# Adding the value and output biases inside the TensorE products in place of on the residual

**Profile.** How to read it: one execution, slowest core, us unless ns; L and a number is a source line. 1 busy time by engine, 2 the same in 40 slices (tenths; PEclk the granted TensorE clock), 3 DMA queues, 4 the chain that set the end, 5 groups by cost and what they waited for, 6 DMA issues and landing times.

```text
span 1295.8 us, 19185 instructions
## 1 busy us (share of the span) xinstructions
PE 1167.2 (90%) x6644; PEld 435.0 (34%) x6644; DVE 1072.5 (83%) x1968; ACT 945.0 (73%) x1593; POOL 463.5 (36%) x523
## 2 busy tenths in 40 slices
PE   4867589999999999999999999999999999969978
PEld 2322211444124432344224431344224431224224
DVE  6699779897898889887998879897898879984256
ACT  4588689676985779675985779765985769775833
POOL 3138566520553226530463226511463203120320
PEclk9969789999999999999999999999999999979989
DMA  8822130211202230102202221012202220001000
GB/s 301 233 80 66 37 95 17 50 43 56 66 17 50 58 104 20 42 22 61 90 18 49 50 74 58 21 29 66 98 17 50 50 66 1 1 0 66 1 1 33
DMA packets 36400, 73.09 MB, mean 56 GB/s; under 512 B 8656, under 2 KB 9040, under 8 KB 35792
## 3 DMA queue, kind: packets, MB, share of 16 engines
q1 hardware_dynamic: 36304, 71.87, 19.6%
HBM read 38.13 MB, written 8.39 MB: 36 GB/s over the span
## 4 chain that ended last, share of the span: by engine, by line
PE 50%; DVE 30%; ACT 8%; issue 5%; POOL 1%; SPq 1%; DMA 0%; POOLq 0%; DVEq 0%; ACTq 0%
DVE nmax L1042 8%; DVE stat L1052 6%; PE b_ps L1492 6%; PE b_ps L1522 6%; PE o_ps L1740 6%; PE z_ps L1546 6%; PE o_ps L1535 6%; PE a_ps L1516 4%; PE o_ps L1492 4%; DVE hmax L1254 3%; PE z_ps L1492 2%; PE z_ps L1740 2%; ACT region L844 2%; PE b_ps L1706 2%; ACT etile L812 2%
## 5 line engine op out<-in xcount | busy, mean ns | idle before, releaser
L812 ACT ACTIVATE etile<-a_ps,nmax 128x512 f32<-128x512 f32 x512 | 352.1, 702 | 87.9 <-DVE nmax L1042 86.7
L1042 DVE TENSOR_REDUCE nmax<-a_ps 128x1 f32<-128x512 f32 x512 | 345.4, 679 | 57.5 <-PE a_ps L1516 55.6
L844 ACT ACTIVATE region<-b_ps,inv2t 128x512 f32<-128x512 f32 x512 | 335.0, 704 | 46.8 <-PE b_ps L1522 43.0
L1052 DVE BATCH_NORM_STATS2 stat<-etile 128x6 f32<-128x512 f32 x492 | 335.3, 684 | 10.2 <-ACT etile L812 10.1
L1516 PE MATMUL a_ps<-kst,qst 96*128 96x512 f16 x512 | 196.3, 392 | 31.7 <-ACT etile L812 25.7
L1522 PE MATMUL b_ps<-qst,kst 97*128 97x512 f16 x512 | 193.8, 388 | 11.0 <-ACT region L986 5.6
L1535 PE MATMUL o_ps<-region,vbuf 128*32 128x512 f32 x1024 | 137.2, 607 | 15.0 <-DVE region L1080 8.7
L708 POOL TENSOR_TENSOR region<-region 128x512 f16<-128x512 f32 x64 | 76.6, 1198 | 193.7 <-ACT region L887 193.2
L1546 PE MATMUL z_ps<-region,ones 128*32 128x512 f32 x1024 | 136.4, 604 | 8.1 <-DVE region L1083 8.1
L1522 PEld LDWEIGHTS b_ps<-qst,kst 97*128 97x128 f16 x512 | 49.6, 97 | 251.0 <-ACT region L844 201.9
L616 POOL TENSOR_TENSOR region<-region 128x512 f32<-128x512 f32 x32 | 40.9, 1277 | 245.8 <-DVE region L1090 245.8
(11 more groups left out here) (325 smaller groups left out, 1997.9 us busy)
## 6 DMA issues: line engine op xcount, KB each, us to landing
kst<-region SPq DMA_DIRECT2D x96, 128.0 KB, 2.3
qst<-region SPq DMA_DIRECT2D x84, 128.0 KB, 2.3
xres<-in_x_dram SPq DMA_DIRECT2D x8, 1024.0 KB, 5.4
out_dram<-xres SPq DMA_DIRECT2D x32, 256.0 KB, 2.0
cin<-in_ctxT_dram SPq DMA_DIRECT2D x30, 256.0 KB, 2.9
cin<-in_x_dram SPq DMA_DIRECT2D x28, 256.0 KB, 2.6
kst<-in_f1T_dram SPq DMA_DIRECT2D x2, 1024.0 KB, 9.8
qst<-in_f2T_dram SPq DMA_DIRECT2D x2, 1024.0 KB, 9.3
```

The costliest lines, as they stand in the source:

```text
L812: nc.scalar.activation(etile[:, k % E_SLOTS, :], a_ps[k % A_BANKS][:, :], ACT.Exp, bias=nmax[:, slot_of(n), t:t + 1], scale=1.0, accum_out ...
L844: nc.scalar.activation(probs[:, (s + 1) % 2, g, :], b_ps[g % 2][:, :], ACT.Exp, scale=inv2t[:, slot:slot + 1]).then_inc(b_exp, 1)
L1042: vec.tensor_reduce(nmax[:, slot_of(k // T), k % T:k % T + 1], a_ps[k % A_BANKS][:, :], AX.X, ALU.max, negate=True).then_inc(a_max, 1)
L1052: vec.bn_stats(stat[:, slot_of(k // T) * T + k % T, :], etile[:, k % E_SLOTS, :]).then_inc(a_stat, covered)
```

**Starting point.**

| what | value |
| --- | --- |
| time, median of 3 runs | 1297.15 us (1296.88 to 1297.59) |
| the profiled execution | 1297.59 us, span 1295.8 us |
| mean granted TensorE clock | 0.97 of full speed |
| PE busy | 1167.2 us (90%), 6644 matmuls |
| DVE busy | 1072.5 us (83%) |
| ACT busy | 945.0 us (73%) |
| POOL busy | 463.5 us (36%) |
| chain that ended last | PE 50%, DVE 30%, ACT 8%, issue 5%, POOL 1% |

**Task.**

```python
def reference(x, ctx, g_xattn, g_ffn, ...):          # x, ctx: 8 x 512 x 512, f32
    x = x + tanh(g_xattn[0]) * attention(layernorm(x), ctx, ctx, ...)
    x = x + tanh(g_ffn[0]) * ffn(layernorm(x), w1, w2)
    return x

def attention(query, key, value, ...):               # 16 heads of 32
    Q = query @ Wq.T + bq
    K = key @ Wk.T + bk
    V = value @ Wv.T + bv
    qk = einsum(Q, K)                                # per head, 512 x 512
    # mean, row maximum and variance of softmax(qk / sqrt(dk)) give, through a small
    # network, one temperature t per head
    attn = softmax(qk / (2 * t))
    out = einsum(attn, V)
    return out @ Wo.T + bo

def ffn(x, w1, w2):                                  # 512 -> 2048 -> 512
    # activations rounded to 8 bits per row, weights to -1, 0, 1 times their mean magnitude
    return bitlinear(gelu(bitlinear(x, w1)), w2)
```

**Change tried.** The joined row goes. The two biases, scaled by 64 and split into a high and a low f16 half, are put into rows 0 and 32 of `bias16`, whose other rows are zero; one more matmul at the end of each V product (32 in all) and of each W product (32 in all), a matrix of ones times `bias16`, adds the bias in PSUM. `bias_product`, `join_biases`, `spread_bv` and `add_bias` are left out. The set-up gets three VectorE operations (two of them on one partition), a memset on GpSimd, and a load of bv spread over 128 partitions in place of a small one. V products wait for them. The two later x tiles of a batch are now loaded ahead of the residual tiles, and the residual waits for its load alone.

```diff
@@ set-up, loads
-                sp.dma_start(bvc[:, :], bv.rearrange("(g p) -> p g", p=P)).then_inc(bv_in, 16)
...
-            sp.dma_start(bias_row[:, :], bo.partition_broadcast(P)).then_inc(bo_in, 16)
+            sp.dma_start(bias_row[:, 0, :], bv.partition_broadcast(P)).then_inc(bias_in, 16)
+            sp.dma_start(bias_row[:, 1, :], bo.partition_broadcast(P)).then_inc(bias_in, 16)
@@ loads of an iteration
                 if has_p and not first:
-                    load_x(i + 1, 0)
-                    load_x(i + 1, 1)
+                    for n in range(T):
+                        load_x(i + 1, n)
                 if has_b:
                     sp.wait_ge(tern_pool, 2)
                     load_res(i - 1)
-                if has_p and not first:
-                    load_x(i + 1, 2)
-                    load_x(i + 1, 3)
@@ GpSimd
-            pool.memset(ones16[:, :], 1.0).then_inc(ones_done, 1)
-            def spread_bv():
...
-            def add_bias(b):
-                pool.wait_ge(res_in, (b + 1) * 16)
-                pool.wait_ge(bias_done, 2)
-                for t in range(T):
-                    pool.tensor_tensor(xres[:, t, :], xres[:, t, :], bias_row[:, :], ALU.add).then_inc(res_biased, 1)
+            pool.memset(ones16[:, :], 1.0).then_inc(bias_step, 1)
+            pool.memset(bias16[:, :, :], 0.0).then_inc(bias_step, 1)
...
                 if has_b:
                     split_y(i - 1, 0)
-                    add_bias(i - 1)
@@ VectorE
             def residual(i, t):
-                dve.wait_ge(res_biased, (i - 1) * T + t + 1)
+                if t == 0:
+                    dve.wait_ge(res_in, i * 16)
...
+            dve.wait_ge(bias_in, 32)
+            dve.wait_ge(bias_step, 2)
+            vec.tensor_scalar(bias_hi, bias_row, WSCALE, None, ALU.mult).then_inc(bias_step, 1)
+            dve.wait_ge(bias_step, 3)
+            vec.tensor_copy(bias16[0:1, :, :], bias_hi[0:1, :, :]).then_inc(bias_step, 1)
+            vec.scalar_tensor_tensor(out=bias16[DK:DK + 1, :, :], in0=bias_row[DK:DK + 1, :, :], scalar=WSCALE,
+                                     in1=bias_hi[DK:DK + 1, :, :], op0=ALU.mult, op1=ALU.subtract) \
+                .then_inc(bias_step, 1)
             weight_lo(2, "v")
             weight_lo(3, "o")
...
-            def join_biases():
...
-                vec.scalar_tensor_tensor(out=bias_row[:, :], in0=bias_row[:, :], scalar=WSCALE, in1=mm_ps[bank_n][:, :],
-                                         op0=ALU.mult, op1=ALU.add).then_inc(mm_free[bank_n], 1)
...
-                vec.tensor_scalar(bias_row[:, :], bias_row[:, :], tg_w[:, 0:1], None, ALU.mult).then_inc(bias_done, 2)
@@ TensorE
                     ins = mat(mm_ps[bank_n][:, :], left[l](c), right[r](c),
-                              start=(c, l, r) == pairs[0], stop=(c, l, r) == pairs[-1])
+                              start=(c, l, r) == pairs[0], stop=bias is None and (c, l, r) == pairs[-1])
+                if bias is not None:
+                    ins = mat(mm_ps[bank_n][:, :], ones16[:, :], bias16[:, bias, :], start=False, stop=True)
                 ins.then_inc(mm_full[bank_n], 1)
...
-                                      [lambda c, w=w: w["o"][:, c, :] for w in (w_hi, w_lo)], tiles_a(C + t))
+                                      [lambda c, w=w: w["o"][:, c, :] for w in (w_hi, w_lo)], tiles_a(C + t), bias=1)
...
-                                          tiles_a(C + T + t) if t < T - 1 or not has_b else ())
+                                          tiles_a(C + T + t) if t < T - 1 or not has_b else (), bias=0)
...
-                def bias_product():
-                    bank_n = take(i, "O")
...
-                    for half in range(2):
-                        for c, l, r in parts:
-                            ins = mat(mm_ps[bank_n][half * HALF:(half + 1) * HALF, :], bv_wide[:, l * C + c, :],
...
                     if first and n == C - 1:
                         pe.wait_ge(w_lo_done, 3)
+                        pe.wait_ge(bias_step, BIAS_STEPS)
                         v_products()
-                        bias_product()
```

More of the change, by code:

```diff
@@ L75 @@
 LOWEST = -3.0e38
-HALF = 64
+BIAS_STEPS = 5
 SETUP_STEPS = G4 + 6
@@ L83 @@
 FIRST_V_AT = {1: 2, 3: 3}
-BIAS_AT = 13
 POOL_CHUNKS, DVE_CHUNKS = (3, 2), (0, 1, 6, 7, 4, 5)
@@ L98, in bank_uses @@
     uses += some("Q", C, has_p)[:2] + some("xq", T, has_b and has_p) + some("Q", C, has_p)[2:]
-    uses += some("V", T, has_p and setup == -1) + some("O", 1, setup == -1)
+    uses += some("V", T, has_p and setup == -1)
     if has_b and not has_p:
@@ L234, in flamingo_kernel @@
         ones16 = sb("ones16", [P, P], F16)
-        bias_row = sb("bias_row", [P, D])
-        bv_parts = sb("bv_parts", [P, 2, C], F16)
-        bvc = sb("bvc", [P, C])
+        bias16 = sb("bias16", [P, 2, D], F16)
+        bias_row = vbuf[0][:, 0:2, :]
+        bias_hi = vbuf[0][:, 2, :].bitcast(F16).rearrange("p (k n) -> p k n", k=2)
         bqk = sb("bqk", [P, 2, C])
@@ L260, in flamingo_kernel @@
         mstep = sb("mstep", [P, 4, H * T])
-        bv_wide = mstep[:, :, :].rearrange("p k n -> p (k n)").bitcast(F16).rearrange("p (k n) -> p k n", n=HALF)
         above = [mstep[:, :, :].rearrange("p k n -> p (k n)").bitcast(F16), region2[:, 0, :].bitcast(F16)[:, 0:S]]
@@ L307, in flamingo_kernel @@
         bq_scaled = sem("bq_scaled")
-        bo_in, bv_in, bias_done = sem("bo_in"), sem("bv_in"), sem("bias_done")
-        ones_done, bv_step, res_biased = sem("ones_done"), sem("bv_step"), sem("res_biased")
+        bias_in, bias_step = sem("bias_in"), sem("bias_step")
         mm_full = [sem(f"mm_full{n}") for n in range(MM)]
@@ L424, in stack @@
                     if b <= 1 and first == 0:
-                        sp.wait_ge(ones_done, 1)
+                        sp.wait_ge(bias_step, 1)
                         sp.dma_start(kst[par][SHIFT:SHIFT + 1, :, :].rearrange("o h n -> o (h n)"),
@@ L596, in make_ternary @@
                     pool.wait_ge(kst_in, 2 * 16 * 3 * G4)
-                elif n == 3:
-                    bank_n, before = mm_use(-1, "O")
-                    pool.wait_ge(mm_full[bank_n], before + 1)
                 for m in range(4):
@@ L740, in body @@
                         split_y(i - 1, C - 1)
-                if first:
-                    spread_bv()
                 if second:
@@ L1333, in _ @@
                                   apply_absolute_value=True).then_inc(f_abs, 1)
-            def join_biases():
-                bank_n, before = mm_use(-1, "O")
-                dve.wait_ge(mm_full[bank_n], before + 1)
-                dve.wait_ge(bo_in, 16)
-                vec.scalar_tensor_tensor(out=bias_row[:, :], in0=bias_row[:, :], scalar=WSCALE, in1=mm_ps[bank_n][:, :],
-                                         op0=ALU.mult, op1=ALU.add).then_inc(mm_free[bank_n], 1)
-                dve.wait_ge(mm_free[bank_n], before + 1)
-                dve.wait_ge(setup_dve, SETUP_STEPS)
-                vec.tensor_scalar(bias_row[:, :], bias_row[:, :], tg_w[:, 0:1], None, ALU.mult).then_inc(bias_done, 2)
             def body(i, par):
@@ L1356, in body @@
                         stat_x(i + 1, X_STATS_AT.index(s))
-                    if second and s == BIAS_AT:
-                        join_biases()
                     if second and s in SUMS_AT:
@@ L1479, in drained, with split_product @@
                 pe.wait_ge(mm_free[bank_n], before + 1)
-            def split_product(bank_n, left, right, tiles=()):
+            def split_product(bank_n, left, right, tiles=(), bias=None):
                 tiles = list(tiles)
@@ L1595, in w_part @@
                         for l, r in ((0, 0), (0, 1), (1, 0)):
-                            ins = mat(mm_ps[bank_n][:, :], yT[:, l, c, t * P:(t + 1) * P], (w_hi, w_lo)[r]["o"][:, c, :],
-                                      start=(c, l, r) == (0, 0, 0), stop=(c, l, r) == (C - 1, 1, 0))
+                            mat(mm_ps[bank_n][:, :], yT[:, l, c, t * P:(t + 1) * P], (w_hi, w_lo)[r]["o"][:, c, :],
+                                start=(c, l, r) == (0, 0, 0), stop=False)
                     if chunks[-1] == C - 1:
-                        ins.then_inc(mm_full[bank_n], 1)
+                        mat(mm_ps[bank_n][:, :], ones16[:, :], bias16[:, 1, :], start=False, stop=True) \
+                            .then_inc(mm_full[bank_n], 1)
                 if has_b and not has_p:
@@ L1642, in v_products @@
                                           [lambda c, w=w: w["v"][:, c, :] for w in (w_hi, w_lo)],
-                                          tiles_a(C + T + t) if t < T - 1 or not has_b else ())
+                                          tiles_a(C + T + t) if t < T - 1 or not has_b else (), bias=0)
                         else:
                             alone(tiles_a(C + T + t))
-                def bias_product():
-                    bank_n = take(i, "O")
-                    pe.wait_ge(bv_step, 3)
```

(8 more changed lines are left out.)

**Forecast.** The prediction took the TensorE chain through the output projection to each batch's residual, and the set-up, to decide the time: 1297.15 + 6.9 + 1.5 - 2.5 = 1303.0 us, range 1298.5 to 1306.5 us.

**After the run.** The edit cost 0.63% of the run time.

The changed kernel takes 1305.49 us (median of 6 runs, 1303.17 to 1306.78) against 1297.37 us before: a ratio of 1.0063, 95% interval 1.0053 to 1.0074, or 8.1 us more.

A forecast was written before the change was run, and what follows sets the result against it.

The forecast's parts named there:

- W products: Output projection before the residual: four more matmuls of 0.216 us delay it 0.86 us a batch, +6.9 us over eight batches.
- V products: Value products of every batch: four added matmuls mostly hide in about 2 us of TensorE waits, +1.5 us in all.
- Set-up: Before the batches: 24 matmuls go, four come, and VectorE loses two bias operations; -2.5 us in all.
- TensorE's lead: Set-up: score tiles up to 4.3 us earlier, but only 0.4, perhaps 1 us gets past the last feed-forward chunk.
- two VectorE operations less: Set-up, behind the last feed-forward chunk: bias operations of 0.67 and 0.81 us go where VectorE bounds, 1.5 us gained.
- three new VectorE operations: Set-up: they fall where VectorE waits for the value weights; no size given.
- GpSimd's additions: Batches: 32 bias additions leave GpSimd, which the chain of waits hardly touches; no gain.
- strongest way to be wrong: Whole kernel: set-up keeps 5.8 us, value products hide wholly, 1298.3 us; chance of the same time 0.17.

**Why the prediction was right in the sum, with one term too small and half of another missing.**

The main cause of the 8.1 us is the 64 bias matmuls on TensorE, which sets the pace of the dense part of every batch. With the 32 of the W products left out the kernel took 1300.99 us, with the 32 of the V products left out 1302.21 us, with both out 1295.92 us, against 1305.49 us changed and 1297.37 us before.

**W products: +6.9 us was predicted, and holds.** The prediction had four more matmuls of 0.216 us delay the last residual of every batch. Leaving these matmuls out gave back 0.86 us a batch (148.24 in place of 149.10 us), 6.9 us over eight batches if each gives as much, and 6.1 us in the whole time by the ratios. TensorE runs without a gap through the K and W products, so each added matmul pushes all that stands behind it; whether it is the first or the last of its product does not matter (1305.1 us and 149.07 us a batch with it first).

The bias matmul takes the same 0.22 us (0.23 us in the chain of waits at 564.71 us) as the others. It sums over all 128 rows, of which two are of use and the others are zero; no run tried one over fewer rows. The Trainium skill, "TensorE: Matmul & The Clock Gate", section "Back-to-back issue gap", gives N / 2.4 + 2.5 ns for an isolated matmul of N columns, which is 216 ns here, and about 131 ns for a sustained stream of 512 columns. The trace agrees with the first and not with the second: in twelve matmuls in a row with their weight loads between them the distance is 216 ns, and the measurement decides.

**V products: +1.5 us was predicted, 2.3 to 3.5 us was measured: this term was too small.** The prediction counted about 2 us of waits of TensorE a batch and let most of the four added matmuls vanish in them. Leaving these matmuls out gave back 0.38 us a batch, 2.3 us over the six iterations in which they stand beside a second pass, 2.7 us if a seventh gives as much, and 3.5 us in the whole time by the ratios. These are the two waits in the kernel before, and then, in the changed one, the last residual and the same two waits:

```profile
561.88 0.38 PE L1516 MATMUL a_ps<-kst,qst 96*128 96x512 f16 x1 [0.88 <-ACT vbuf L925]
569.99 0.38 PE L1665 MATMUL b_ps<-ident,region 128*128 128x128 f16 x4 [1.22 <-ACT region L887]
```

```profile
554.10 0.75 DVE L1147 SCALAR_TENSOR_TENSOR xres<-z_ps,tg_w,xres 128x512 f32<-128x512 f32 x1 [0.49 <-PE z_ps L1462]
566.03 0.38 PE L1485 MATMUL a_ps<-kst,qst 96*128 96x512 f16 x1 [0.88 <-ACT vbuf L896]
573.78 0.38 PE L1622 MATMUL b_ps<-ident,region 128*128 128x128 f16 x4 [0.87 <-ACT region L858]
```

The first, 0.88 us, is for the copy of a V product out of PSUM, which the added matmuls themselves delay: it is 0.88 us in both traces and moves along. Only the second, at the last transpose of the quantised rows, could take something up, and it shrank from 1.22 to 0.87 us. The last residual came 3.43 us later than before in the trace (554.10 against 550.67 us) and the Q products 4.15 us later (566.03 against 561.88 us), so that the V matmuls pushed these by 0.72 us. Of that 0.35 us was absorbed at the last transpose, and 0.37 us went on, because this transpose needs the PSUM bank of the second Q product. With the bias left out of the first three V products and kept in the fourth, the 0.38 us a batch was gone (148.68 us, 148.72 us with no V bias at all) and the chain went back to VectorE; the fourth is hidden. The 0.35 us is the slack by which the TensorE chain was ahead of the VectorE chain (residual, statistics, normalisation, quantisation) before; the three matmuls used it up and turned the TensorE chain into the one that ends last.

**Set-up: -2.5 us was predicted, of it 0.4 to 1 us from TensorE's lead and 1.5 us from two VectorE operations less. The lead was cut short as predicted; the second part missed.** The 24 matmuls of the bias product went, the score tiles came 3.5 us earlier (56.09 in place of 59.59 us), and at the sum of the last feed-forward chunk ScalarE waited 3.04 us for the load, as predicted. The three new VectorE operations fell into a wait for the value weights, as predicted too: it shrank from 2.88 to 0.37 us. The step that failed is the 1.5 us for the two bias operations, on a stretch that VectorE was said to bound. The operation behind them, the first ternary one, waits for ScalarE, whose work stands behind that same sum, and came at 75.17 in place of 75.71 us:

```profile
75.71 2.33 DVE L1312 SCALAR_TENSOR_TENSOR f<-kst,whalf,f 128x2048 fp8e4<-128x2048 f32 x1
```

From there on VectorE was 0.38 us ahead in the changed kernel, no more. In the six traces of kernels that have the changed set-up and load the whole chunk, the score tile that VectorE took up at 128.87 us before came at 128.38 to 129.06 us: at most 0.5 us of lead. With the last chunk's load cut to a quarter the sum came 2.16 us earlier and the kernel took 1307.37 us all the same, because the next gate, the split of the context chunks on GpSimd, then came 2 us later.

In the timed runs what is left without any bias matmul is 2.3 us faster than before (1.2 to 3.5 us), about 0.5 us of it in the batches (0.07 us each). The rest, 0.7 to 3 us, includes 2.5 us, but the traces don't show it as the set-up's lead: it would have to come behind 129 us or at the end, and two traces with the same set-up work and the same number of matmuls (bias matmul last and first) differ by 1.54 us at the first residual (246.76 and 245.22 us). How much the set-up is worth in whole time stays open within these bounds.

**GpSimd's additions: no gain was predicted, and hardly any came.** GpSimd lost 39.5 us of work; a batch without bias matmuls is 0.07 us shorter.

**The prediction's strongest way to be wrong, 1298.3 us, not slower**, needed the set-up to keep its lead and the V products to hide. Neither happened; the load of the last chunk was issued at 57.99 us, 0.44 us later than before. Of the 2.5 us between 1303.0 us forecast and 1305.49 us measured, the V term makes 0.8 to 2.0 us; the W term by whole times was up to 0.8 us too large, and the set-up term lies between 1.8 us too large a gain and 0.5 us too small a one. So the closeness of the sum is partly luck: its terms are known no better than this.

**What to carry to other kernels.**

Work that moves off an engine with idle time (GpSimd here, 36% busy) onto one that paces the stage is paid for, however small: the four W bias matmuls of a batch cost all of their 0.86 us, the four V bias matmuls 0.38 of theirs. A matmul with a constant of two useful rows out of 128 costs as much as any other, and its place in the product does not matter. Before counting an idle gap as shelter, look at what ends it: a wait for the very result that is being delayed does not absorb anything, and a parallel chain protects only by its own lead, 0.35 us here. A lead won in a set-up that is fed by DMA lasts only to the next load or the next engine that was waiting for one, so look for the second gate too.

**What the runs showed of the hardware that was not expected.**

With the last feed-forward chunk cut to a quarter, a cast on GpSimd of 128 x 512 f32 to f16 that started 0.66 us into a VectorE operation of 2.79 us on two SBUF operands took 2.61 us; it ended at 76.28 us, 0.5 us behind that operation's end at 75.80 us. All 28 such casts of the changed kernel took 0.61 us. The VectorE operation is longer too, the more of it falls beside GpSimd's subtraction before that cast: 2.33 us in the kernel before, where that had ended, 2.50 us in the changed one, where it ran on for 0.35 us, and 2.79 us here, where it ran on for 0.66 us. So the earlier chunk was paid back. The Trainium skill, "SBUF — State Buffer", section "Terms", says that VectorE and GpSimd share one port pair, held by one of them for a full instruction, so that the other is blocked. The trace agrees for the cast; the VectorE operation lost less than the overlap, 0.17 of 0.35 us and 0.46 of 0.66 us.

The traces differ from run to run in how long TensorE's granted clock stands at half (1.2 GHz) in place of full (2.4 GHz) in the first 190 us, where TensorE has idle stretches. Windows of 152 to 190 us, first without any bias matmul, then in the changed kernel (length, busy PE, PEld, DVE, ACT, POOL, granted clock, DMA share, GB/s):

```profile
152.00:190.00 38.00, 25.44 (x139) 6.88 (x143) 28.69 (x56) 29.51 (x52) 25.37 (x21) 0.78 0.32 84
```

```profile
152.00:190.00 38.00, 26.68 (x132) 6.78 (x132) 27.11 (x53) 28.44 (x50) 25.28 (x21) 0.70 0.33 84
```

The kernel with a mean clock of 0.78 there had its first residual at 245.30 us, the one with 0.70 at 246.76 us, of which 0.22 us is the W bias matmul. The kernel with the bias matmul first, which has as many matmuls as the changed one, had 0.73 there and 0.95 from 120 to 152 us (the changed one 0.88), and its first residual at 245.22 us. Of ten runs without the W bias matmuls eight had a mean granted clock of 0.965 to 0.967 and took 1299.6 to 1302.0 us, and two had 0.972 and took 1296.4 and 1296.8 us. So single whole times say little on effects of 1 to 2 us in this kernel, and the distance between equal tiles of two batches, in the part where the clock is full throughout (1.00 from 300 to 1050 us), says much.
